# Cross attention and feed-forward on one core: GpSimd's weight split and residual addition in small pieces, behind the next group's normalisation

**Trace summary.** The page is one execution under the profiler, slowest core; times in us unless marked ns, Lnnn a source line. Parts: engine busy times, 40 slices in busy tenths (PEclk is TensorE's granted clock), DMA queues, the critical chain, the costliest instruction groups (busy, mean ns, idle before and its releaser), DMA issues. The chain is left out here.

```text
span 853.9 us, 18393 instructions
## 1 busy us (share of the span) xinstructions
PE 777.9 (91%) x6448; PEld 634.7 (74%) x6480; DVE 619.4 (73%) x1281; ACT 448.1 (52%) x896; POOL 444.0 (52%) x464
## 2 busy tenths in 40 slices
PE   3899999997899999997899899799999998799998
PEld 3577777775777777786687788677778787587777
DVE  4346555546899999999457646799999999666643
ACT  2233333323687777777345233677777777444332
POOL 3223333225898998995012302799989997011110
PEclk9699999999999999999899999999999999999999
DMA  8100000020000000000110020000000000000000
GB/s 301 48 14 14 14 13 0 2 106 1 1 7 5 6 6 4 5 8 7 35 71 0 0 105 1 0 6 7 4 5 6 6 4 7 8 15 12 25 25 25
DMA packets 12591, 19.84 MB, mean 23 GB/s; under 512 B 928, under 2 KB 11648, under 8 KB 11904
## 3 DMA queue, kind: packets, MB, share of 16 engines
q1 hardware_dynamic: 12544, 19.21, 6.5%
HBM read 15.03 MB, written 2.10 MB: 20 GB/s over the span
## 5 line engine op out<-in xcount | busy, mean ns | idle before, releaser
L1503 POOL TENSOR_TENSOR rnorm<-ss,neg_half 128x8 f32<-128x8 f32 x64 | 106.9, 1671 | 6.2 <-POOL ss L1500 1.6
L1123 DVE TENSOR_REDUCE x_nm<-bank_set 128x8 bf16<-128x1024 f32 x32 | 39.2, 1225 | 69.6 <-PE bank_set L517 69.6
L854 ACT ACTIVATE x_E<-bank_set 128x1024 f32<-128x1024 f32 x32 | 32.8, 1026 | 104.0 <-PE bank_set L533 104.0
L448 PE MATMUL bank<-att_hi,hT_hi 128*128 128x512 f32 x188 | 83.0, 442 | 4.2 <-DVE hT_lo L1070 4.1
L1510 POOL TENSOR_TENSOR qk<-qk_a,qk_b 128x512 f32<-128x512 f32 x60 | 77.0, 1283 | 0.0
L450 PE MATMUL bank<-att_hi,hT_lo 128*128 128x512 f32 x188 | 74.9, 398 | 0.0
L449 PE MATMUL bank<-att_lo,hT_hi 128*128 128x512 f32 x188 | 74.6, 397 | 0.0
L920 ACT ACTIVATE squares<-bank 128x512 f32<-128x512 f32 x62 | 37.1, 598 | 71.3 <-PE bank L450 71.3
L1516 POOL TENSOR_TENSOR qk<-qk,rnorm 128x512 f32<-128x512 f32 x64 | 66.9, 1045 | 2.9
L1553 POOL TENSOR_SCALAR rstd<-mv 128x4 f32<-128x4 f32 x8 | 1.6, 196 | 125.0 <-DVE mv L1348 125.0
L448 PE MATMUL bank_set<-ffn_hi,u_hi 128*128 128x256 f32 x192 | 61.1, 318 | 3.6 <-DVE u_lo L1070 3.6
(11 more groups left out here) (166 smaller groups left out, 2639.5 us busy)
## 6 DMA issues: line engine op xcount, KB each, us to landing
stage<-in_wffn SPq DMA_DIRECT2D x2, 2176.0 KB, 8.6
stage<-in_watt SPq DMA_DIRECT2D x2, 2048.0 KB, 10.2
ctx_sb<-in_ctx SPq DMA_DIRECT2D x8, 256.0 KB, 2.6
out<-y_all SPq DMA_DIRECT2D x8, 256.0 KB, 2.1
y_shift<-y_all SPq DMA_DIRECT2D x32, 63.5 KB
x_all<-in_x SPq DMA_DIRECT2D x1, 1792.0 KB, 10.1
wx_sb<-in_wx SPq DMA_DIRECT2D x1, 1024.0 KB, 6.7
select_sb<-in_select SPq DMA_DIRECT2D x1, 384.0 KB, 6.0
```

What stands on the lines that cost most here:

```text
L448: nc.tensor.matmul(out_ap, l_hi, r_hi, start=first, stop=False)
L1123: nc.vector.tensor_reduce(x_nm[q % 2][:, :].rearrange("p (i n) -> p i n", i=2), bank_set[q % 2][:, :, :].rearrange("p i (n t) -> p i n t", ...
L1503: nc.gpsimd.tensor_tensor(rnorm[:, n, :], ss[:, n, :], neg_half[:, 0:H], ALU.pow).then_inc(g.rnorm_ready, 1)
```

**Old kernel.**

- median of 3 runs: 849.69 us (849.53 to 852.12)
- profiled execution, own time: 855.67 us
- span of its trace: 853.9 us
- TensorE (PE) busy: 777.9 us (91%)
- VectorE (DVE) busy: 619.4 us (73%)
- ScalarE (ACT) busy: 448.1 us (52%)
- GpSimd (POOL) busy: 444.0 us (52%)
- mean granted TensorE clock: 0.974

**Computes.**

```python
x = x + xattn(layernorm(x), ctx, ctx, Wq, bq, Wk, bk, Wv, bv, Wo, bo)
x = x + ffn_stack(layernorm(x), wqkv, q_scale, k_scale, wo, ln_g, ln_b, w1, b1, w2, b2)

def _layer(x, ...):                      # ffn_stack: two of these
    ...                                  # x = x + local attention, heads of 64, window 128
    h = shift_token(x)                   # second half of the features from the token before
    mu = h.mean(-1, keepdims=True)
    var = h.var(-1, keepdims=True)
    h = (h - mu) / jnp.sqrt(var + 1e-05) * lg + lb
    h = h @ w1 + b1                      # 256 -> 2 x 682
    a, g = jnp.split(h, 2, axis=-1)
    h = a * jax.nn.gelu(g, approximate=False)
    return x + h @ w2 + b2
```

**Modification.**

`add_x` works on one tile at a time, four operations of 256 columns in place of one of 1024. The split of the next layer's weights, `split_next_weights`, works on 128 columns at a time: eight pairs of a rounding copy and a subtraction in place of one pair of 1024 columns. Both now begin once VectorE has normalised the next group (`fz_ready`); before, the splits had no wait on that, and `add_x` waited for the group's own normalisation, one group earlier.

```diff
+PIECES = 8
...
+        def split_next_weights(j):
+
+            n = WATT // GROUPS // PIECES
+            for k in range(PIECES):
+                cols = bass.ds(j * (n * PIECES) + n * k, n)
+                nc.gpsimd.tensor_copy(att_hi[:, cols], stage[:, cols]).then_inc(g.att_w_hi, 1)
+                pool.wait_ge(g.att_w_hi, j * PIECES + (PAIRS + k + 1))
+                last = nc.gpsimd.tensor_tensor(att_lo[:, cols], stage[:, cols], f(att_hi[:, cols]), ALU.subtract)
+            last.then_inc(g.att_w_made, 1)
...
         def add_x(gr, n):
 
-            pool.wait_ge(g.fz_ready, gr + 1)
-            y = tiles_of(y_all, n * GT, GT)
-            nc.gpsimd.tensor_tensor(y, y, tiles_of(x_all, n * GT, GT), ALU.add).then_inc(g.x_added, 1)
+            for t in range(GT):
+                y = tiles_of(y_all, n * GT + t, 1)
+                last = nc.gpsimd.tensor_tensor(y, y, tiles_of(x_all, n * GT + t, 1), ALU.add)
+            last.then_inc(g.x_added, 1)
...
             with pool.Fori(0, GROUPS - 1) as j:
                 ffn_power(j + (g0 + 1))
+                wait_apart(pool, g.fz_ready, j + (g0 + 2), g.wait_carried)
                 if l == DEPTH - 1:
                     add_x(j + g0, j)
                 if l + 1 < DEPTH:
-                    n = WATT // GROUPS
-                    if l == 0:
-                        pool.wait_ge(g.watt_loaded, 32)
-                    split_weights(att_hi, att_lo, j * n, n, g.att_w_hi, g.att_w_made, j + (PAIRS + 1))
+                    pool.wait_ge(g.watt_loaded, 32)
+                    split_next_weights(j)
             if l == DEPTH - 1:
                 add_x(g0 + GROUPS - 1, GROUPS - 1)
             if l + 1 < DEPTH:
-                split_weights(att_hi, att_lo, (GROUPS - 1) * n, n, g.att_w_hi, g.att_w_made, PAIRS + GROUPS)
+                split_next_weights(GROUPS - 1)
```

**Outcome.** Faster: a run takes 1.3% less time than it did.

The changed kernel took 841.4 us (median of 4 runs, 839.32 to 843.78); the kernel before, in the same comparison, 850.9 us (4 runs, 849.53 to 858.49). The medians lie 9.5 us apart; over all runs the ratio is 0.987, 95% interval 0.983 to 0.991: 1.3% or about 11 us of 850, where 0.7% was forecast. The profiled execution took 842.61 us, the span of its trace is 840.9 us. L1357 of the kernel before is L1358 now, L448 is L449, L1070 is L1071.

What follows compares the result with a forecast made beforehand. TensorE was taken to bound the feed-forward, stopped by VectorE delivering late. Recovering 7.9 us less 1.9 us for the pieces gave 6.0 us net, so 849.7 - 6.0 = 843.7 us, stated as 843.5, range 840 to 848 us.

Steps and rivals of the forecast that it cites:

- The mechanism: Feed-forward: a VectorE operation on SBUF data waits for the whole GpSimd operation; normalisation 2.49 us, elsewhere 0.34 us.
- What the work cost before: Looped feed-forward groups: TensorE waits of 6.4 us plus 1.5 us of full-speed work lost to the clock, 7.9 us.
- the four largest waits: TensorE's waits of 0.9, 1.4 and 2.2 us in layer 0 and 1.9 us in layer 1, 6.4 us together.
- the 2.2 us wait: Third group of layer 0: TensorE's clock fell after it to 0.74 and 0.50, losing 1.5 us of full-speed work.
- the 1.9 us wait of layer 1: Last looped group of layer 1: a TensorE wait counted in the 6.4 us, with no clock loss charged.
- The price of the pieces: Gate's u_lo subtractions meet 128-column pieces: one delay of about 0.31 us in each of six groups, 1.9 us.
- The rival case, 854 us: Pieces catch all some five VectorE subtractions per group, 9 us, plus 3 us for clock drops; slower, chance 0.05.
- The later end of the splits: Layer 0's weight splits end later, but the next layer needs them only some 20 us after; no cost charged.

**Why the forecast had the direction and not the size.**

**Main cause.** A large GpSimd operation on SBUF data held up VectorE's operations with two SBUF inputs, TensorE waited for VectorE, and behind the longest waits its clock fell as well. A turn is the time from one group's `rstd` operation on GpSimd to the next. The four stretches of the feed-forward that can be compared (the second turn of each layer, the third group of layer 0 up to the next layer's first norm, the last norm of layer 1 to the end) took 151.5 and 154.7 us in two traces of the kernel before, 141.5 us changed, and 140.5 us with GpSimd's splits and additions all but left out. The changed kernel recovers 10.0 of 11.0 and 13.2 of 14.2 us that this work cost there. It took 841.4 us, 1.3% less than before. That time lies in the forecast's 840 to 848 us, but the range was set against 849.7 us, and a saving of 1.3% is more than the 1.1% at its lower end.

**The mechanism, right.** The forecast read it from a 2.50 us subtraction on GpSimd beside a normalisation that took 2.49 us in place of 0.34. The normalisation of all groups fell from 34.3 to 22.2 us, 346 ns an operation throughout. The Trainium skill, page "SBUF — State Buffer", section "Who interferes with whom", says that a VectorE instruction with two SBUF inputs contends with a GpSimd instruction that reads SBUF, and that whichever comes second is blocked for the whole of the other. The traces agree, in both directions. In the kernel before, the subtraction that makes the low part of the gate's result (`u_lo`, 0.68 us elsewhere) took 2.26 us when it started 0.64 us into a large GpSimd operation:

```profile
487.94 2.36 POOL L1460 TENSOR_TENSOR att_lo<-stage,att_hi 128x1024 fp32r<-128x1024 f32 x1
488.58 2.26 DVE L1070 TENSOR_TENSOR u_lo<-u,u_hi 128x512 fp32r<-128x512 f32 x1
```

In the changed kernel a GpSimd copy that started 0.09 us behind a `u_lo` took 0.76 us in place of 0.29. The forecast said this of every VectorE operation on SBUF data, which is too wide: the gate's product, with one of its inputs in PSUM, kept its 0.74 us beside a running GpSimd subtraction.

**What the work cost before: 7.9 us, the step that failed.** The forecast put TensorE's loss at 6.4 us of waits and 1.5 us of lowered clock. Of these 7.9 us, 7.0 lie in the four stretches, and there the work cost 11.0 us in one trace of the kernel before and 14.2 us in the other. The term was too small for three reasons.

- The forecast added only the four largest waits. The smaller ones in the same lists (0.2 and 0.2 in layer 0; 0.4 and 0.2, 0.6 and 0.2, 0.6 in layer 1) make 2.4 us more. The second turn of layer 1, which the forecast left at nothing, was 1.3 us longer than without the work.
- A turn lost more than its listed waits. The second turn of layer 0 lists 1.6 us and is 2.1 us longer than without the work; that of layer 1 lists 0.8 and is 1.3 us longer.
- The fall of the clock behind the 2.2 us wait was taken at the 1.5 us of one trace. All three traces that had the wait had the fall, and it cost 1.7, 3.4 and 3.4 us of full-speed work; the five traces without the wait had no fall in that stretch. The whole stretch of that group shrank by 4.5 and 6.1 us, where the forecast had 3.7 less 0.3. In the second trace the clock fell behind the 1.9 us wait of layer 1 as well, at 1.7 us.

What the lists leave out can be read from TensorE's timeline in the kernel before (second turn of layer 0):

```profile
457.49 0.39 PE L449 MATMUL bank<-zf_lo,ffn_hi 128*128 128x512 f32 x1
457.72 0.40 PE L450 MATMUL bank<-zf_hi,ffn_lo 128*128 128x512 f32 x1
459.49 0.51 PE L448 MATMUL bank_set<-zf_hi,ffn_hi 128*128 128x512 f32 x1 [1.38 <-DVE u L1376]
459.84 0.39 PE L449 MATMUL bank_set<-zf_lo,ffn_hi 128*128 128x512 f32 x1
```

A listed wait runs from the end of one matmul's row to the start of the next. Without a wait these matmuls start every 0.23 us, well before the row ahead ends. From start to start the wait listed at 1.38 us took 1.77 us, so 1.54 us were lost, and the next start came 0.35 us later, which is 0.12 us more. The turn's second wait, listed at 0.17 us, took 0.45 us from start to start and 0.22 us to the next, where 0.12 is usual: 0.43 us lost. Together that is the 2.1 us; the same count gives the 1.3 us of layer 1.

Some of these waits were no steady loss. The 0.9 us in the first turn of layer 0 is absent in the second trace of the kernel before, where the clock had not fallen at the entry and the turn took 26.74 us against 26.72 changed. Where the clock had fallen there, the turn took 29.24 us with the old splits (the kernel with only the addition changed) and 28.26 us without the work. The 0.4 and 0.2 us in the first turn of layer 1 are absent in the second trace too.

**The price of the pieces: 1.9 us, in the wrong place.** The forecast charged one delay of 0.31 us, an eighth of 2.50, in each of six groups. A subtraction of 128 columns took 0.46 us on GpSimd, and yet in layer 0 the pieces cost nothing: 26.32 us against 26.31 without the work, and 42.12 against 42.12. No `u_lo` on TensorE's path was stretched there in the third group (0.70 us, and 1.46 us for two); where the two engines met, it was mostly GpSimd that waited. In layer 1 the additions of 256 columns took about 1 us each (4.03 us for four), which the forecast's 0.31 us did not allow for, and stretched `u_lo` from 0.68 to 1.20 us, at 0.5 us a stretch. That the total over the four stretches, 1.0 us, is near the 1.2 us forecast for them is luck. Whether the additions cost more because they are longer or because they follow each other without a gap was not tested.

**The rival case, 854 us, didn't occur.** It took the pieces to catch every subtraction on TensorE's path; the largest wait left is 0.3 us, and the clock did not fall behind any of them.

**The later end of the splits** was rightly taken as free: they end at 496.5 us of the span, some 22 us ahead of the next layer's first norm, and that stretch is as long as without them.

**Size or place.** Small pieces begun as early as before took 0.987 of the time before; large operations begun later 0.991. In layer 0 either is nearly enough (within 0.4 us and 1.5 us of the changed kernel over its two stretches). In layer 1 neither alone is: the two stretches took 74.5 us with small pieces, 75.2 us with a later start, 73.1 us with both and 76.5 us before. The split and the addition act apart: with only the splits changed 0.990, with only the addition changed 0.993.

**To carry to other kernels.**

On an engine that isn't the bottleneck, the length of one operation can matter more than its total: GpSimd was busy 16 us longer and the kernel 1.3% faster, since no single operation held VectorE for long. Cutting alone is not always enough: four additions of 256 columns that still ran beside the normalisation held VectorE nearly as long as one of 1024 (1.85 against 2.05 us in a turn of layer 1). To cost such a wait, count from the start of one matmul to the start of the next, or compare the loop turn with one that lacks the work; here the list of waits held 1.6 of 2.1 us. And price the fall of the clock behind a TensorE wait from more than one trace.

**What the runs showed of the hardware.**

The granted clock fell from 2.4 to 1.2 GHz (1.00 to 0.50) behind the 2.2 us wait of the third group in three traces of three, with a loss of 1.7 to 3.4 us; behind the 1.9 us wait of layer 1 in one trace of three; behind none of the waits of 1.4 us or less in these loops. In the first trace of the kernel before, 512-column matmuls started every 0.23 us ahead of the wait and every 0.43 us behind it. The code ahead of the feed-forward, the same in all kernels, lost between 10.2 and 18.8 us of full-speed clock (added up over 2 us windows), and the feed-forward began between 392 us, where the least was lost, and 399 us, where the most was. Single executions of one kernel differ by several microseconds (839.32 to 843.78 for the changed one), so the turns are the better measure.
